# A new order of work and of weight loads, and the context product as three passes of high and low halves

## What was changed

The lists of all five engines get another order, with other positions of the groups in it (`scores` of both graphs now belong to `ahead`, `attend` to `now`), and the banks get other tiles. All 27 weight pieces get a staging place each, in tiles that are still unused, and their loads are issued at once by SyncE and ScalarE in turns; the high and low parts are made before the first scores' bias, and the first `fetch_probs` waits for all of them. The context product's operands are each split into a high half (ScalarE) and a low half (DVE for `att`, GpSimd for `hlin`), and the product is made by `split_product`.

```diff
-STAGES = 4 * G
 BANK_TILES = [   # all eight lists differ
...
-        att = sb("att", [P, G, N])
+        att_hi = sb("att_hi", [P, G, N], F32R)
+        att_lo = sb("att_lo", [P, G, N], F32R)
         hlin = sb("hlin", [P, G, D + ONES])
+        hlin_hi = sb("hlin_hi", [P, G, D + ONES], F32R)
+        hlin_lo = sb("hlin_lo", [P, G, D + ONES], F32R)
...
+        stage = (thirds(probsT, 8, "p b a h q -> p (b a h q)") + ... )   # 27 places
...
         def load_weights(engine, c0, c1):
-            for c in range(c0, c1):
-                if c >= STAGES:
-                    engine.wait_ge(w_lo_ready, c - STAGES + 1)
-                engine.dma_start(stage[c % STAGES], w[:, c // FB, c % FB, :]) \
-                    .then_inc(stage_loaded[c % STAGES], 16)
+            for c in range(c0, c1, 2):
+                engine.dma_start(stage[c], w[:, c // FB, c % FB, :]).then_inc(stage_loaded[c // FB], 16)
...
             def fetch_probs(g, b):
                 sp.wait_ge(probs_parked[b].sem, apart(sp, g.value(probs_parked[b], 16 * NQ)))
+                if g.first:
+                    sp.wait_ge(w_lo_ready, CHUNKS)
...
+            def hlin_low(g, l, b):                     # GpSimd
+                pool.wait_ge(hlin_hi_ready[l].sem, g.value(hlin_hi_ready[l], b + 1))
+                nc.gpsimd.tensor_tensor(hlin_lo[:, b], hlin[:, b], hlin_hi[:, b].bitcast(F32), ALU.subtract) \
+                    .then_inc(hlin_split[l].sem, 1)
...
+            def att_high(g, l):                        # ScalarE
+                act.wait_ge(att_ready[l].sem, g.value(att_ready[l], 1))
+                wait_layer_before(act, g, l, ctx_done, G)
+                nc.scalar.activation(att_hi[:], u[:], ACT.Identity).then_inc(att_hi_ready[l].sem, 1)
+            def hlin_high(g, l, b):                    # ScalarE
+                act.wait_ge(hlin_ready[l].sem, g.value(hlin_ready[l], b + 1))
+                wait_layer_before(act, g, l, ctx_done, b + 1)
+                nc.scalar.activation(hlin_hi[:, b], hlin[:, b], ACT.Identity).then_inc(hlin_hi_ready[l].sem, 1)
...
             def weigh(g, l):
                 dve.wait_ge(exp_ready[l].sem, g.value(exp_ready[l], 1))
-                wait_layer_before(dve, g, l, ctx_done, G)
-                nc.vector.tensor_tensor(att[:], u[:], adj1[l][:, 0], ALU.mult).then_inc(att_ready[l].sem, 1)
+                nc.vector.tensor_tensor(u[:], u[:], adj1[l][:, 0], ALU.mult).then_inc(att_ready[l].sem, 1)
+            def att_low(g, l):
+                dve.wait_ge(att_hi_ready[l].sem, g.value(att_hi_ready[l], 1))
+                nc.vector.tensor_tensor(att_lo[:], u[:], att_hi[:].bitcast(F32), ALU.subtract) \
+                    .then_inc(att_split[l].sem, 1)
...
             def context(g, l, b):
                 tile, = take(g, "ctx", l, b)
-                pe.wait_ge(att_ready[l].sem, g.value(att_ready[l], 1))
-                pe.wait_ge(hlin_ready[l].sem, g.value(hlin_ready[l], b + 1))
-                nc.tensor.matmul(tile[:, 0:D + ONES], att[:, b], hlin[:, b], start=True, stop=True) \
-                    .then_inc(ctx_done[l].sem, 1)
+                pe.wait_ge(att_split[l].sem, g.value(att_split[l], 1))
+                pe.wait_ge(hlin_split[l].sem, g.value(hlin_split[l], b + 1))
+                split_product(tile[:, 0:D + ONES], att_hi[:, b], att_lo[:, b], hlin_hi[:, b], hlin_lo[:, b],
+                              True, True).then_inc(ctx_done[l].sem, 1)
...
             def body(ahead, now, behind, leaving, last, past, gone):    # TensorE, the new list
+                if leaving: make_n(leaving, 0, 2)
+                if leaving: make_hlin(leaving, 0, 1)
+                if ahead: make_qk(ahead, 0)
+                if past: context(past, 1, 0)
+                if ahead: make_qk(ahead, 1)
+                if past: context(past, 1, 1)
+                if ahead: make_qk(ahead, 2)
+                if leaving: make_u(leaving, 0)
+                if now: attend(now, 0)
+                if ahead: scores(ahead, 0)
+                if last: make_n(last, 1, 0)
+                if last: make_n(last, 1, 1)
+                if ahead: scores(ahead, 1)
+                if last: make_n(last, 1, 2)
+                if leaving: context(leaving, 0, 0)
+                if leaving: context(leaving, 0, 1)
+                if now: attend(now, 1)
+                if last: make_u(last, 1)
+                if ahead: make_v(ahead, 0)
+                if ahead: make_v(ahead, 1)
+                if last: make_hlin(last, 1, 0)
+                if behind: make_n(behind, 0, 0)
+                if behind: make_n(behind, 0, 1)
+                if behind: make_hlin(behind, 0, 0)
+                if last: make_hlin(last, 1, 1)
```

More of the change, by code:

```diff
@@ L45 @@
 BANK_TILES = [
[L46 to L56, removed]
+    [Tile("scores", (0,), 0), Tile("scores", (1,), 0), Tile("hlin", (0, 0), 2)],
+    [Tile("ctx", (1, 0), 5), Tile("scores", (0,), 0), Tile("scores", (1,), 0), Tile("v", (1,), 0)],
+    [Tile("qk", (2,), 0), Tile("scores", (0,), 0), Tile("scores", (1,), 0), Tile("u", (1,), 4)],
+    [Tile("qk", (0,), 0), Tile("ctx", (1, 1), 5), Tile("scores", (0,), 0), Tile("scores", (1,), 0), Tile("n",
+     (0, 0), 2)],
+    [Tile("n", (0, 2), 3), Tile("oT", (0,), 1), Tile("ctx", (0, 1), 3)],
+    [Tile("u", (0,), 3), Tile("oT", (1,), 1), Tile("hlin", (1, 0), 4), Tile("hlin", (1, 1), 4)],
+    [Tile("qk", (1,), 0), Tile("n", (1, 1), 4), Tile("ctx", (0, 0), 3), Tile("n", (0, 1), 2)],
+    [Tile("hlin", (0, 1), 3), Tile("n", (1, 0), 4), Tile("n", (1, 2), 4), Tile("v", (0,), 0)],
 ]
@@ L229, in residual_graph_blocks @@
         att_ready = [events(f"att_ready{l}", 1) for l in range(L)]
+        att_hi_ready = [events(f"att_hi_ready{l}", 1) for l in range(L)]
+        att_split = [events(f"att_split{l}", 1) for l in range(L)]
         hlin_done = [events(f"hlin_done{l}", G) for l in range(L)]
         hlin_ready = [events(f"hlin_ready{l}", G) for l in range(L)]
+        hlin_hi_ready = [events(f"hlin_hi_ready{l}", G) for l in range(L)]
+        hlin_split = [events(f"hlin_split{l}", G) for l in range(L)]
         ctx_done = [events(f"ctx_done{l}", G) for l in range(L)]
@@ L253, in residual_graph_blocks @@
         out_ready = events("out_ready", G)
+        consts0_loaded = sem("consts0_loaded")
         consts_loaded = sem("consts_loaded")
-        stage_loaded = [sem(f"stage_loaded{s}") for s in range(STAGES)]
+        stage_loaded = [sem(f"stage_loaded{which}") for which in range(NW)]
         w_hi_ready = sem("w_hi_ready")
@@ L273, in residual_graph_blocks, with thirds @@
         CHUNKS = NW * FB
-        CHUNKS0 = 3 * FB
-        CHUNKS_PART = 3
-        stage = [t[:, b, 0:D] for t in (z, hlin, y, res1) for b in range(G)]
+        CHUNKS_QK, CHUNKS0, CHUNKS1 = 2 * FB, 3 * FB, 5 * FB
+        CHUNKS_PART = (CHUNKS - CHUNKS1) // FB
+        def thirds(t, n, pattern):
+            flat = t[:].rearrange(pattern)
+            return [flat[:, k * D:(k + 1) * D] for k in range(n)]
+        stage = (thirds(probsT, 8, "p b a h q -> p (b a h q)") + [turned[:, k * D:(k + 1) * D] for k in range(2)]
+                 + thirds(x1T, 2, "p a b f q -> p (a b f q)") + thirds(x1_kept, 2, "p b n -> p (b n)")
+                 + thirds(nT, 4, "p f b s n -> p (f b s n)") + thirds(z, 2, "p b n -> p (b n)")
+                 + thirds(y, 2, "p b n -> p (b n)") + thirds(h1T, 2, "p a b f q -> p (a b f q)")
+                 + thirds(res1, 2, "p b n -> p (b n)") + thirds(o, 1, "p b a f q -> p (b a f q)"))
         def emptied(what, at):
@@ L431, in store, with more_weights @@
                 sp.dma_start(out[g.index()], res1[:]).then_inc(stored.sem, 16)
-            load_weights(sp, 0, CHUNKS0)
+            def more_weights(g, part):
+                if g.first:
+                    load_weights(sp, 0, CHUNKS)
             def body(ahead, now, behind, leaving, last, past, gone):
+                if behind: park_o(behind, 1)
+                if leaving: load_adj1(leaving, 0)
                 if ahead: load_xT(ahead)
+                if ahead: more_weights(ahead, 0)
                 if ahead: load_adj0(ahead)
-                if behind: park_o(behind, 0)
-                if behind: park_o(behind, 1)
-                if behind: fetch_o(behind, 0)
+                if behind: fetch_o(behind, 1)
+                if last: park_y(last)
+                if last: load_adj1(last, 1)
+                if now: park_probs(now, 0)
                 if last: fetch_y(last)
-                if behind: fetch_o(behind, 1)
-                if last: load_adj1(last, 1)
-                if leaving: keep_x1(leaving)
+                if now: load_x(now)
+                if now: fetch_probs(now, 0)
+                if now: park_probs(now, 1)
                 if gone: store(gone)
-                if now: load_x(now)
-                if now: park_probs(now, 0)
+                if behind: park_x1(behind)
+                if now: fetch_probs(now, 1)
+                if behind: fetch_x1(behind)
```

(173 more changed lines are left out.)

5 lines of the change are left out of this document (removed).

## The computation

```python
# attention, per graph
scores = q @ k.T / sqrt(32) + beta * adj          # 12 heads of 32, masked where adj == 0
x1 = layernorm(x + softmax(scores) @ v)
# two layers, h = x1 at first
for l in range(2):
    u_left  = h @ (h @ W_left[l].T).T / sqrt(384)
    u_right = h @ (h @ W_right[l].T).T / sqrt(384)
    u = u_left * triu(adj) + u_right * triu(adj, 1).T
    e = exp(u) * adj
    attention = e / (e.sum(-1) + 1e-10)
    ctx = attention @ (h @ W_lin[l].T + b_lin[l])   # the context product
    h = relu(norm(ctx) * ln_a[l] + ln_b[l])
out = layernorm(x1 + h)
```

## Baseline

| what | value |
|---|---|
| time, median of 3 | 2714.95 us |
| profiled execution, its own time | 2730.03 us |
| its span | 2728.2 us |
| TensorE (PE) busy | 2501.1 us, 92% of the span |
| PE weight loads (PEld) busy | 2315.2 us, 85% |
| VectorE (DVE) busy | 2293.6 us, 84% |
| ScalarE (ACT) busy | 1412.5 us, 52% |
| GpSimd (POOL) busy | 1016.2 us, 37% |
| DMA | 527.25 MB, mean 193 GB/s |
| chain that ended last | PE 42%, DVE 22%, DMA 19% (17% fetching `probsT`), SyncE's issue 10% |
| context product (L1061), span of one recorded matmul | median 487 ns, 512 recorded |
| `weigh` (L823), 128x256 on DVE | median 424 ns, 128 times |
| high part of a weight piece (L562) and low part (L686) | 0.42 to 0.53 us, 0.43 to 0.55 us in the chain |

### Its profile

One profiled execution on the slowest core, in us unless ns is written; L12 is line 12 of the kernel. 1 busy time (PEld: TensorE's weight loads), 2 busy tenths in 40 slices (PEclk: granted clock), 3 DMA queues, 4 the chain that ended last, 5 costly groups with the idle time before them and its releaser, 6 DMA issues.

```text
span 2728.2 us, 84775 instructions
## 1 busy us (share of the span) xinstructions
PE 2501.1 (92%) x26624; PEld 2315.2 (85%) x26624; DVE 2293.6 (84%) x7900; ACT 1412.5 (52%) x4764; POOL 1016.2 (37%) x1163
## 2 busy tenths in 40 slices
PE   3799999999999999999999999999999999999986
PEld 3688889888888888888898888888888898898875
DVE  3678898898888888898898898898898898898875
ACT  4454554554554554554555554555555565465442
POOL 0133343443343443443443433433433443343343
PEclk7899999999999999999999999999999999999998
DMA  4667667667666667666667666666666666666652
GB/s 139 181 195 215 196 191 215 200 183 214 192 188 210 205 181 215 200 182 208 203 185 214 201 184 211 200 185 211 201 185 211 202 194 207 197 194 214 189 160 72
DMA packets 373446, 527.25 MB, mean 193 GB/s; under 512 B 107408, under 2 KB 299408, under 8 KB 373392
## 3 DMA queue, kind: packets, MB, share of 16 engines
q1 hardware_dynamic: 369936, 522.03, 64.0%
q10 hardware_dynamic: 3456, 4.53, 0.5%
HBM read 299.90 MB, written 226.49 MB: 193 GB/s over the span
## 4 chain that ended last, share of the span: by engine, by line
PE 42%; DVE 22%; DMA 19%; SPq 10%; issue 6%; ACT 1%; DVEq 0%; POOL 0%; ACTq 0%; POOLq 0%
DMA probsT<-probs_area 17%; PE ps L957 10%; PE ps L958 10%; PE ps L959 10%; PE ps L1042 5%; SPq L373 5%; DVE gated L811 4%; DVE scored L744 4%; PE ps L1061 3%; DVE att L823 2%; PE ps L1003 2%; PE ps L1016 2%; DVE u L818 2%; DVE hlin L829 2%; DVE turned L800 2%
## 5 line engine op out<-in xcount | busy, mean ns | idle before, releaser
L957 PE MATMUL ps<-hT_hi,w_lo 128*128 128x256 f32 x2304 | 665.7, 289 | 7.4 <-POOL hT_lo L519 5.8
L958 PE MATMUL ps<-hT_lo,w_hi 128*128 128x256 f32 x2304 | 646.0, 280 | 0.0
L959 PE MATMUL ps<-hT_hi,w_hi 128*128 128x256 f32 x2304 | 645.3, 280 | 0.0
L592 ACT ACTIVATE scored<-scored,neg_max 128x128 f32<-128x128 f32 x1536 | 594.2, 395 | 58.1 <-DVE inv_sum L757 48.2
L957 PEld LDWEIGHTS ps<-hT_hi,w_lo 128*128 128x128 f32 x2304 | 434.9, 189 | 18.1 <-issue 7.1
L958 PEld LDWEIGHTS ps<-hT_lo,w_hi 128*128 128x128 f32 x2304 | 434.9, 189 | 8.7 <-issue 0.3
L959 PEld LDWEIGHTS ps<-hT_hi,w_hi 128*128 128x128 f32 x2304 | 434.0, 188 | 0.0
L733 DVE CUSTOM_DVE_ANT_0 scored<-ps,bias 128x128 f32<-128x128 f32 x1536 | 339.1, 287 | 67.5 <-PE ps L1003 65.6
L483 POOL TENSOR_TENSOR xT_lo<-xT_raw,xT_hi 128x768 fp32r<-128x768 f32 x64 | 124.9, 1951 | 677.4 <-DVE xT_hi L703 677.4
L618 ACT ACTIVATE u<-u 128x256 f32<-128x256 f32 x128 | 53.6, 418 | 594.5 <-DVE u L818 594.5
L957 PE MATMUL ps<-xT_hi,w_lo 128*128 128x256 f32 x1152 | 328.2, 285 | 33.0 <-POOL xT_lo L483 33.0
(11 more groups left out here) (84 smaller groups left out, 5867.1 us busy)
## 6 DMA issues: line engine op xcount, KB each, us to landing
probs_area<-scored SPq DMA_DIRECT2D x512, 192.0 KB, 3.1
probsT<-probs_area SPq DMA_DIRECT2D x128, 768.0 KB, 6.8
xT_raw<-in_xT SPq DMA_DIRECT2D x64, 384.0 KB, 6.5
adj<-in_adj SPq DMA_DIRECT2D x192, 128.0 KB, 2.9
x_nat<-in_x SPq DMA_DIRECT2D x64, 384.0 KB, 2.9
o_area<-turned SPq DMA_DIRECT2D x512, 48.0 KB, 1.7
o<-o_area SPq DMA_DIRECT2D x128, 192.0 KB, 2.5
x1T_area<-turned SPq DMA_DIRECT2D x256, 96.0 KB, 1.9
```

What stands on the lines that cost most here:

```text
L592: last = nc.scalar.activation(scored[:, b, :, n], scored[:, b, :, n], ACT.Exp, bias=neg_max[:, b, n:n + 1], scale=-1.0, accum_out=row_sum[ ...
L957: nc.tensor.matmul(out_, a_lo, b_hi, start=start, stop=False)
L958: nc.tensor.matmul(out_, a_hi, b_lo, start=False, stop=False)
L959: return nc.tensor.matmul(out_, a_hi, b_hi, start=False, stop=stop)
```

## Measured

The kernel now needs 4.0% less time.

The changed kernel takes 2605.53 us (2604.64 to 2606.82) beside 2714.89 us for the kernel before in the same series: 0.9598 of it, with a 95% interval of 0.9581 to 0.9615, or 109 us less. That lies inside the range.

A forecast was written before the change was run, and what follows sets the result against it. The prediction took TensorE to bound the kernel where the change acts. From 2715 us it took 31 for the shorter product, 26 for idle time and 8 for weight loads, giving 2650 us, between 2570 and 2730.

The forecast's parts named there:

- The split product holds TensorE 0.53 instead of 0.65 us, 31 us in all.: Context product on TensorE: three passes replace a plain product, four per step, saving 0.5 us a step, some 31 us.
- VectorE gains two subtractions, some 36.5 us a step, still below TensorE.: VectorE's list: two added subtractions of about 0.42 us make some 36.5 us a step, below TensorE's 38.3.
- the pipeline covers the longer wait for the operands: Before the context product: it waits longer for its operands, but the pipeline can cover that; no size given.
- A fifth to a quarter of TensorE's idle time goes, 0.4 us a step.: New order of the lists: part of TensorE's about 2 us idle per step goes, 0.4 us a step, 26 us in all.
- The chain runs through an 8 us fetch.: Old order: the chain runs through an 8.04 us fetch of the turned probabilities, with VectorE pieces before it.
- Loading all weights at once gives some 8 us.: First stage, where weight pieces alternate with softmax pieces: loading all weights at once should give some 8 us.
- The in-order lists with longer splits make a loop that is longer than a step.: Rival in SyncE's and VectorE's lists: loop through the fetch 0.9 us over a step, about 2770 us; slower had chance 0.18.

## Looking back

### Why the prediction was right in its direction and wrong in some of its terms

The forecast was 2650 us between 2570 and 2730, most likely faster; the kernel takes 2605.5 us. It gained 109 us where 65 were forecast, and that this still lies inside owes much to a range 160 us wide. The main cause of the measured gain is the new order of the lists, with its banks and weight loads: with the old plain product put back into it, the kernel took 2659.75 us beside 2733.28 (73.5 us less). The rest came with the halves, and the runs point to the early release of the single tile `hlin` by them more than to the shorter product: with a second tile `hlin` and still the plain product the new order took 2569.52 us, 90 us less than with one tile, and with the halves and the three passes in place of that tile 2598.85 us. A second `hlin` in the old order gained nothing (2729.84 beside 2720.17 us). How the 54 to 61 us that the halves brought divide between the release and the shorter product was not measured apart.

**"The split product holds TensorE 0.53 instead of 0.65 us, 31 us in all."** The size per product was right: its three passes ran from 999.94 to 1000.47 us. The step that failed is the one from there to the end: relieving TensorE was taken as time saved. The changed kernel, with the shorter product, is 29 us slower than the same order with the plain product and two `hlin` tiles, and TensorE is busy only 0.12 us less of a step than there (38.30 and 38.42 us), where 0.5 us was forecast. What the halves did bring was unforeseen: they copy `hlin` away, so that VectorE needs no longer wait for a context product to read it. With one tile and the plain product VectorE waited 2.28 us of a step there, and TensorE 1.36 us for VectorE; with two tiles both waits were gone. The code of the change has it: in `copy_hlin`, which fills the tile, the wait for "product done" becomes one for "split done".

The Trainium skill, in FP8 and Floating Point Precision, section TensorE Precision Notes, says that a true float32 product takes four passes. The traces agree: 0.65 us for the plain one and 0.53 us for three passes, about 0.16 and 0.18 us a pass.

**"VectorE gains two subtractions, some 36.5 us a step, still below TensorE."** The busy time was about right: 378.18 of 400 us with steps of 39.07 us is 36.9 us. That it therefore costs nothing, and that the pipeline covers the longer wait for the operands, was wrong. TensorE waits 0.8 us a step for the low half of `att`. Taking three quarters of the gating off VectorE made the changed kernel 25 to 32 us faster, though that takes no work off TensorE. In the middle of the run VectorE was 95% busy, below TensorE's 98%, and still held it at one place of each step, which the sums did not show.

**"A fifth to a quarter of TensorE's idle time goes, 0.4 us a step."** This is the term of the sum that was mis-sized: idle time fell from 20.2 to 7.9 us in 400 us of the middle, from about 2.1 to 0.8 us a step, three times as much. Steps went from some 41 to 39.07 us. The new order with the plain product and one tile still idled 13.6 of 400 us, so part of the fall came with the halves.

**"The chain runs through an 8 us fetch."** It did, but the fetch did not hold the kernel before by itself. With half of it left out the idle time moved from `attend` to the context product and 0.3% was gained. Leaving out three quarters of VectorE's gating gave 59 us. The two together fit an old order with several loops of almost the same length that pass through VectorE's list; the loops themselves were not traced one by one.

**"Loading all weights at once gives some 8 us."** The first group's result came 9.2 us earlier; which part of that the loads have and which the order was not tried apart.

**"The in-order lists with longer splits make a loop that is longer than a step."** This did not happen in the new lists. It did where the same pieces were put into the old lists: 3537.65 us, though not through the fetch but with VectorE waiting up to 8.3 us for ScalarE's high half. Not settled: which single move in the new lists brings the 73.5 us, and what three passes would be worth in lists that spare VectorE the low half.

### What to carry to other kernels

When a change copies an operand before it is used, read what the copy frees, not only what the faster operation saves; a second tile may bring the gain without the extra work, as it did here (2569.52 us with the tile, 2598.85 with the halves). A wait that a chain shows at 17% is worth only what the next loop leaves: where idle time just moves to another place when the wait is taken away, the order of the lists is the thing to change. Price work that is added to a nearly full in-order engine by the places where others wait for it, not by its sum beside the busiest engine.

### What the runs showed of the hardware

The same VectorE instruction took three times as long, in 53 of 62 cases, when it started while GpSimd worked on SBUF tiles. In one step of the changed kernel `weigh` (L866, two SBUF inputs, 128x256), the slow one's `att_low` (L870), and the GpSimd work at that time (start, length):

```profile
1011.15 1.23 DVE L866 TENSOR_TENSOR u<-u,adj 128x256 f32<-128x256 f32 x1
1013.63 0.88 DVE L870 TENSOR_TENSOR att_lo<-u,att_hi 128x256 fp32r<-128x256 f32 x1
1026.16 0.42 DVE L866 TENSOR_TENSOR u<-u,adj 128x256 f32<-128x256 f32 x1
```

```profile
1011.02 1.09 POOL L552 TENSOR_TENSOR res<-y,ln 128x384 f32<-128x384 f32 x1 [3.77 <-DVE y L913]
1012.18 1.08 POOL L554 TENSOR_TENSOR res<-res,ln 128x384 f32<-128x384 f32 x1
1026.74 1.03 POOL L529 TENSOR_TENSOR hlin_lo<-hlin,hlin_hi 128x386 fp32r<-128x386 f32 x1 [7.03 <-ACT hlin_hi L653]
```

The slow one started beside L552 and ended 0.27 us after it; the fast one ran in a pause of GpSimd. Over the whole run, all 53 slow ones (1.22 to 1.23 us) started behind a running L552 and ended 0.28 us after it. Nine others started behind one as well and kept their 0.42 us, and there L552 took 1.43 to 1.53 us, where its median is 1.09. The slow one lies in the stretch of VectorE that TensorE waits for, and the `att_low` behind it took 0.88 us beside a shortest of 0.42. The Trainium skill's GPSIMD Engine Reference, section Specifications, says that GpSimd's SBUF interfaces are shared with VectorE and that instructions with two SBUF inputs contend for them; the trace agrees with 1.23 beside 0.42 us. That moving GpSimd's work away would give this time back was not tried.
